# First stage of a four-layer block: input and first MLP products in three rounded parts, and the next group's tile turned inside the last chunk

### What does this kernel compute?

```
h = layernorm(x_normed) * ln_w + ln_b
z, x, B, C, dt = split(h @ in_proj_w.T)          # 256 -> 1288
dt = softplus(dt + dt_bias)
y = ssd_scan(x, dt, -exp(A_log), B, C) + Dp * x  # 8 heads of 64, state 64
y = y * silu(z)
y = y * rsqrt(mean(y * y) + EPS) * norm_w
mamba = y @ out_proj_w.T
mlp = gelu(h @ fc1_w.T + fc1_b) @ fc2_w.T + fc2_b  # 256 -> 1024 -> 256
return mamba + mlp + x_normed
```

### What was edited?

The weights WIN and WF1 and the turned tile HT are each split in two: a high part, rounded to F32R, and a low part, the rest, rounded too. Each float32 product becomes the sum of three F32R products: high by high, high by low, low by high. ScalarE writes the tile twice (HTF in float32, in the place of XNB, and HTH), GpSimd subtracts them to get HTL. The weights are split once, at the start of the stage.

The turn "T" of the next group moves between the turn "GT" of this group's chunk 2 and the outputs of chunk 3; VectorE writes the next H before the last MLP unit; the gate G1 of chunk 3 is computed before its state update. "PAD" moves behind "CUM", so that "Z" begins in the bank that "CUM" used. To make room, LX and LX2 hold two chunks in place of four, and the spreads of chunks 2 and 3 move into the scan; EXPS shares CAT's place, UN that of H. The loop over groups is taken apart into a first, a middle and a last body.

```
-        plan = [("T", k) for k in range(KD)]
-        plan += [("X", c) for c in range(GT)]
+        LEAD = KD
+        plan = [("X", c) for c in range(GT)]
...
-        plan += [("CUM", 0)]
+        plan += [("CUM", 0), ("PAD", 0)]
...
-                  ("O", 0), ("E", 3), ("GT", 1), ("O", 1), ("F2", 3), ("GT", 2), ("O", 2),
-                  ("GT", 3), ("O", 3))]
-        plan += [("PAD", 0)]
+                  ("O", 0), ("E", 3), ("GT", 1), ("O", 1), ("F2", 3), ("GT", 2), ("T", 0),
+                  ("T", 1), ("O", 2), ("GT", 3), ("O", 3))]
...
+        WIN_PARTS = (slice(CX, CC), slice(CC, CEND), slice(CZ, CX))
...                                               # VectorE
+                take(v, i, "PAD", 0)
+                V.memset(PAUSE[:, :], 0.0).then_inc(pp_read[seat[("PAD", 0)] % 2], 1)
...
-                for c in range(GT):
+                def spread(c):
                     n = 2 * N32
+                    if c >= 2:
+                        v.wait_ge(pp_full, LEAD + i * UNITS + seat["E", c - 2] + 1)
...
+                spread(0)
+                spread(1)
...                                               # in carry(c)
                     V.tensor_tensor(Y1[:, :], PY[:, :], XSKIP[c % 2][:, :], ALU.add
                                     ).then_inc(y_used, 1)
+                    if c == GT - 1:
+                        gate(c)
...
                 before(0)
+                spread(2)
                 before(1)
+                spread(3)
                 carry(0)
...
                 projected(1)
+                if not last:
+                    write_h(i + 1)
                 mlp(3)
                 carry(3)
-                if not last:
-                    write_h(i + 1)
                 projected(2)
...
+            for n, cols in enumerate(WIN_PARTS):
+                v.wait_ge(win_high, n + 1)
+                V.tensor_tensor(WINL[:, :, cols], WIN[:, :, cols], WINH[:, :, cols].bitcast(F32),
+                                ALU.subtract).then_inc(win_low, 1)
...                                               # GpSimd
+            def low_part(k):
+                G.tensor_tensor(HTL[:, k, :], HTF[:, k, :], HTH[:, k, :].bitcast(F32),
+                                ALU.subtract).then_inc(ht_low, 1)
...
                 inverse_rms(2)
+                if not last:
+                    for k in range(KD):
+                        read(g, i, "T", k)
+                        low_part(k)
                 inverse_rms(3)
...
+            g.wait_ge(wf1_high, 1)
+            G.tensor_tensor(WF1L[:, :, :], WF1[:, :, :], WF1H[:, :, :].bitcast(F32), ALU.subtract
+                            ).then_inc(wf1_low, 1)
...                                               # ScalarE
+            for cols in WIN_PARTS:
+                A.activation(WINH[:, :, cols], WIN[:, :, cols], ACT.Copy).then_inc(win_high, 1)
+
+            def turned(bank, k):
+                A.activation(HTF[:, k, :], bank[:, :], ACT.Identity, bias=LNB[:, k:k + 1],
+                             scale=LNW[:, k:k + 1])
+                return A.activation(HTH[:, k, :], bank[:, :], ACT.Identity,
+                                    bias=LNB[:, k:k + 1], scale=LNW[:, k:k + 1])
...
+                if first:
+                    a.wait_ge(c_rest, C_REST)
+                    A.activation(WF1H[:, :, :], WF1[:, :, :], ACT.Copy).then_inc(wf1_high, 1)
...
                 square_and_turn(2)
+                read(a, i, "F2", GT - 1)
+                for k in range(KD):
+                    bank, done = take(a, i, "T", k)
+                    turned(bank, k).then_inc(done, 1)
                 square_and_turn(3)
...                                               # TensorE
+                def by_token(kind, at, cols):
+                    w = slice(at, at + cols)
                     for c in range(GT):
+                        t = slice(c * P, (c + 1) * P)
+                        out = put(kind, c)
+                        for k in range(KD):
+                            T.matmul(out[:, 0:cols], HTH[:, k, t], WINH[:, k, w],
+                                     start=(k == 0), stop=False)
+                            T.matmul(out[:, 0:cols], HTH[:, k, t], WINL[:, k, w],
+                                     start=False, stop=False)
+                        pe.wait_ge(ht_low, i * KD + KD)
+                        for k in range(KD):
+                            ins = T.matmul(out[:, 0:cols], HTL[:, k, t], WINH[:, k, w],
+                                           start=False, stop=(k == KD - 1))
+                        ins.then_inc(pp_full, 1)
+
+                def by_column(name, high, low, at):
+                    w = slice(at, at + P)
+                    out = put(*name)
+                    for k in range(KD):
+                        T.matmul(out[:, :], high[:, k, w], HTH[:, k, :], start=(k == 0),
+                                 stop=False)
+                        T.matmul(out[:, :], high[:, k, w], HTL[:, k, :], start=False,
+                                 stop=False)
+                        ins = T.matmul(out[:, :], low[:, k, w], HTH[:, k, :], start=False,
+                                       stop=(k == KD - 1))
                     ins.then_inc(pp_full, 1)
...
                 mlp(3)
                 turn(2)
+                turn_next()
                 outputs(3)
                 project(2)
                 turn(3)
                 project(3)
-                T.transpose(put("PAD", 0)[:, 0:P], IDENT[:, :], IDENT[:, :]).then_inc(pp_full, 1)
```

More of the change, by code:

```diff
@@ L111, in mamba_stage @@
         N32 = GT * HEADS
-        WIN = sb("WIN", [P, KD, CEND])
-        WF1 = sb("WF1", [P, KD, INTER])
+        with nc.sbuf_tensor("mb_WIN", [P, KD, CEND], F32) as WIN:
+            pass
+        WINL = sb("WINL", [P, KD, CEND], F32R)
+        with nc.sbuf_tensor("mb_WF1", [P, KD, INTER], F32) as WF1:
+            pass
+        WF1L = sb("WF1L", [P, KD, INTER], F32R)
+        WINH = sb("WINH", [P, KD, CEND], F32R)
+        WF1H = sb("WF1H", [P, KD, INTER], F32R)
         WF2 = sb("WF2", [P, FC1_TILES, D])
@@ L121, in mamba_stage @@
         IDENTB = sb("IDENTB", [P, P], BF16)
-        LX = sb("LX", [P, N32, P], F32R)
-        LX2 = sb("LX2", [P, N32 // 2, P], F32R)
+        LX = sb("LX", [P, 2, HEADS, P], F32R)
+        LX2 = sb("LX2", [P, 2, HEADS // 2, P], F32R)
         ROWS = sb("ROWS", [P, N32])
         PAIRS = sb("PAIRS", [P, N32 // 2])
-        SIDEF = sb("SIDEF", [P, P])
         SIDE = sb("SIDE", [P, P], F32R)
@@ L150, in mamba_stage @@
         XNB = sb("XNB", [P, GT, D])
+        HTF = (XNB[:, :, :].rearrange("p c d -> p (c d)")
+               .rearrange("p (k x) -> p k x", k=KD))
         H = sb("H", [P, GT, D])
-        HT = sb("HT", [P, KD, GROUP])
+        HTH = sb("HTH", [P, KD, GROUP], F32R)
+        HTL = sb("HTL", [P, KD, GROUP], F32R)
         BT = sb("BT", [P, KV, GROUP])
@@ L166, in mamba_stage @@
         CAT = sb("CAT", [P, 3, N32])
-        EXPS = sb("EXPS", [P, 3, N32])
+        EXPS = CAT
         NEGL = sb("NEGL", [P, N32])
@@ L180, in mamba_stage @@
         G1 = sb("G1", [P, D_INNER])
+        SIDEF = G1[:, 0:P]
         SQ = sb("SQ", [P, D_INNER])
@@ L187, in mamba_stage @@
         U = sb("U", [P, GT, D])
-        UN = sb("UN", [P, GT, D])
+        UN = H
         PP = [pb(f"PP{n}", [P, GROUP]) for n in range(2)]
@@ L199, in mamba_stage @@
         act_prep = sem("act_prep")
+        win_high = sem("win_high")
+        win_low = sem("win_low")
+        wf1_high = sem("wf1_high")
+        wf1_low = sem("wf1_low")
+        ht_low = sem("ht_low")
         x_in = sem("x_in")
@@ L262, in read @@
             u = seat[name]
-            wait(eng, pp_read[u % 2], i * (UNITS // 2) + u // 2 + 1)
+            eng.wait_ge(pp_read[u % 2], LEAD // 2 + i * (UNITS // 2) + u // 2 + 1)
         def take(eng, i, *name):
             u = seat[name]
-            eng.wait_ge(pp_full, i * UNITS + u + 1)
+            eng.wait_ge(pp_full, LEAD + i * UNITS + u + 1)
             return PP[u % 2], pp_read[u % 2]
         PREPARED = 16
+        WIN_PARTS = (slice(CX, CC), slice(CC, CEND), slice(CZ, CX))
+        X_PART, C_PART, Z_PART = 1, 2, 3
         block = ctx.enter_context(nc.Block())
@@ L282, in _ @@
             for dst, src in ((DSK[:, :], d_skip), (TRI[:, :], tri_d), (MASKF[:, :], mask_d),
-                             (ROWS[:, :], rows_d), (PAIRS[:, :], pairs_d), (SIDEF[:, :], side_d),
+                             (ROWS[:, :], rows_d), (PAIRS[:, :], pairs_d), (SIDEF, side_d),
                              (KEEP[:, :], keep_d),
@@ L328, in write_h @@
                 v.wait_ge(rstd, j * 2 + 2)
+                wait(v, x_done, (j - 1) * GT)
                 for c in range(GT):
@@ L391, in body @@
                         ins = V.tensor_tensor(
-                            out[0:n, at, :],
+                            out[0:n, c % 2, :, :],
                             LT[0:n, :].bitcast(F32).unsqueeze(1).to_broadcast([n, k, P]),
```

(123 more changed lines are left out.)

### Where does the old version spend its time?

One profiled execution on the slowest core, in us unless ns is written; L12 is line 12 of the kernel. 1 busy time (PEld: TensorE's weight loads), 2 busy tenths in 40 slices (PEclk: granted clock), 3 DMA queues, 4 the chain that ended last, 5 costly groups with the idle time before them and its releaser, 6 DMA issues. The chain is left out here.

```text
span 2863.0 us, 44741 instructions
## 1 busy us (share of the span) xinstructions
PE 2408.0 (84%) x14174; PEld 1519.7 (53%) x14199; DVE 1523.2 (53%) x3328; ACT 1204.7 (42%) x2488; POOL 781.2 (27%) x1051
## 2 busy tenths in 40 slices
PE   7999999999788899903889999999999444999980
PEld 4676567656665477703453343333433343888870
DVE  4544354445443133365678989899880451222227
ACT  3334333432231112222347878888788221222222
POOL 2333233323326033313340011020110463222222
PEclk9999999999978999956898999999999557999995
DMA  3000000000033022232731313223100521111115
GB/s 125 1 0 0 0 0 0 0 0 0 8 123 102 16 89 88 88 127 84 142 118 24 46 24 46 30 40 46 24 2 1 220 87 60 52 51 51 51 42 176
DMA packets 94226, 156.54 MB, mean 55 GB/s; under 512 B 16664, under 2 KB 65656, under 8 KB 93688
## 3 DMA queue, kind: packets, MB, share of 16 engines
q1 hardware_dynamic: 81048, 119.23, 16.4%
q0 software_dynamic: 13056, 35.73, 3.3%
HBM read 97.96 MB, written 63.27 MB: 56 GB/s over the span
## 5 line engine op out<-in xcount | busy, mean ns | idle before, releaser
L2318 DVE TENSOR_REDUCE at_M<-at_MRING 128x1 f32<-128x512 f32 x1024 | 637.1, 684 | 109.5 <-PE at_MRING L2528 106.4
L2435 ACT ACTIVATE at_PB<-at_RING 128x512 f32<-128x512 f32 x1024 | 555.0, 597 | 106.4 <-PE at_RING L2540 80.3
L2556 PE MATMUL at_PO<-at_PB,at_VS 128*17 128x256 f32 x4096 | 324.7, 389 | 10.9 <-ACT at_OS L2442 10.9
L2540 PE MATMUL at_RING<-at_QS,at_KS 49*128 49x512 f32 x1024 | 278.5, 503 | 6.6 <-DMA at_QS<-shift_rows 6.5
L2528 PE MATMUL at_MRING<-at_KS,at_QS 48*128 48x512 f32 x1024 | 229.7, 416 | 21.5 <-DMA at_KS<-qk_rows 19.1
L2540 PEld LDWEIGHTS at_RING<-at_QS,at_KS 49*128 49x128 f32 x1024 | 111.6, 185 | 209.0 <-ACT at_PB L2435 165.7
L1680 DVE CAST ex_XTH<-ex_PX 128x256 fp32r<-128x256 f32 x75 | 31.8, 425 | 277.8 <-PE ex_PUP L1726 263.4
L2250 POOL TENSOR_TENSOR at_FU<-at_FU,at_BO 128x256 f32<-128x256 f32 x32 | 23.0, 731 | 550.6 <-ACT at_FU L2420 550.6
L2556 PEld LDWEIGHTS at_PO<-at_PB,at_VS 128*17 128x17 f32 x4096 | 69.1, 95 | 195.2 <-ACT at_PB L2435 146.0
L1747 PE MATMUL ex_PY<-moe_WD,ex_HT 128*128 x576 | 136.2, 379 | 0.0
L2528 PEld LDWEIGHTS at_MRING<-at_KS,at_QS 48*128 48x128 f32 x1024 | 109.1, 191 | 44.4 <-DMA at_KS<-qk_rows 19.5
(11 more groups left out here) (306 smaller groups left out, 4827.9 us busy)
## 6 DMA issues: line engine op xcount, KB each, us to landing
ex_XG<-routed_rows SPq DMA_DIRECT2D x156, 128.5 KB, 2.1
cb_GY<-expert_rows SPq DMA_DIRECT2D x32, 512.0 KB, 5.2
at_QS<-qk_rows SPq DMA_DIRECT2D x96, 128.0 KB, 4.6
at_KS<-qk_rows SPq DMA_DIRECT2D x96, 128.0 KB, 7.4
qk_rows<-at_HI SPq DMA_DIRECT2D x16, 512.0 KB, 3.7
qk_rows<-at_LO SPq DMA_DIRECT2D x16, 512.0 KB, 4.5
moe_WU<-in_up SPq DMA_DIRECT2D x8, 1024.0 KB
routed_rows<-in_spare SPq DMA_DIRECT2D x2, 2056.0 KB, 14.4
```

The source lines that it names most:

```text
L2318: V.tensor_reduce(M2[q % 2][:, e, pair, qt, half:half + 1], MRING[u % NM][:, :], AX.X, ALU.max).then_inc(m_read, 1)
L2435: A.activation(PB[(2 * p + e) % PBUF][:, :], take("S", p, e)[:, :], ACT.Exp, scale=SCALE).then_inc(ring_read, 1)
L2540: T.matmul(put("S", p, e)[:, :], KS[rows, 2 * quad + pair, kt * P:(kt + 1) * P], QS[rows, 2 * quad + pair, g * GROUP:(g + 1) * GROUP], sta ...
L2556: ins = T.matmul(PO[32 * j:32 * j + VW, cols], VS[b][:, kt, head * VW:(head + 1) * VW], PB[(4 * step + j) % PBUF][:, cols], start=(kt == 0 ...
```

### How long did it take before?

| | |
|---|---|
| time, median of 3 runs (lowest, highest) | 2854.14 us (2848.45, 2866.42) |
| profiled execution: its time, its span | 2864.97 us, 2863.0 us |
| TensorE busy, whole span | 2408.0 us (84%) |
| VectorE, ScalarE, GpSimd busy, whole span | 1523.2, 1204.7, 781.2 us |

### What did the forecast say?

The prediction took TensorE to bound the first stage; 69 us from products plus 17 from the boundary minus 3 for splitting weights made 83 us off 2854, put down as 2774 us, between 2752 and 2802.

### What happened to the run time?

New time over old: 0.9839, so faster.

The kernel takes 2810.85 us (2810.34 to 2812.22), against 2858.25 us (2848.45 to 2866.42) before: ratio 0.9839, interval 0.9809 to 0.9868. That is 47 us less, where the terms of the forecast came to 83 (which gives 2771 us; 2774 was put down), and it lies outside the forecast range of 2752 to 2802. In the profiled executions, whose spans differ by 53.7 us, the first matmul of the next stage starts at 740.64 us in place of 788.60, so 48.0 us of it lie in the first stage. What follows that matmul is the same code in every kernel here and took 2063.0 to 2074.4 us in the six profiled executions; a few us between whole times show nothing by themselves. The last matmul of the first stage ends at 771.8 us before and at 723.8 after, so the stage was longer than the 735 us given ahead.

What follows compares the result with a forecast made beforehand.

Steps and rivals of the forecast that it cites:

- the 735 us given ahead: Length of the first stage: about 735 us, bound by TensorE.
- The products: First stage, input and first MLP weights: three rounded matmuls for each float32 product, 302.4 us becoming 233, 69 us less.
- The step that failed: Group boundaries: the earlier turn and gate should end most of TensorE's 31 us of waits, 17 us taken as saved.
- X, priced at 15.8 us saved: The X products in all eight groups: 15.8 us of the 69 us forecast for the three-part products.
- the clock would hold up better with fewer gaps: TensorE in the first stage: clock, below 1.00 in three windows, should hold up better with fewer gaps; no separate size.
- The mechanism of the products: 512-column products on TensorE: float32 costs about 0.87 us, three rounded ones 0.69, starting 0.23 us apart.
- The forecast for these units: B and C, Z and F1 in the first stage: 53 us saved by the three-part products.
- The boundary: Where one group of four tiles ends and the next begins: fewer TensorE waits, 17 us saved.
- the Z wait: First Z product waits for the bank VectorE empties after the cumulative sums: perhaps 1 us in each of eight groups.
- The start: First group: splitting the weights costs some 3 us, partly hidden behind the loads.
- The spreads moved into the scan: Two spread steps moved into the scan fall where VectorE waits for TensorE anyway; no cost counted.
- The way in which no gain would have come: Products start 0.3 us apart, not 0.23, and each boundary gains a 3 us wait: time about 2850 us.

### Why was the prediction wrong?

**The main cause.** The products gave most of what they promised, and the reordering of the units took no wait off TensorE, where 17 us were counted for it. The step that failed is that one: it was said that the move would end most of the 31 us of waits at the group boundaries, and they were 30.9 us before and 31.9 after, for other banks. X, priced at 15.8 us saved, failed with it, in part for the same reason. The change saved 47.9 us of the first stage; 45.5 of that are B, C, Z and F1, in which TensorE is held up by hardly anything but its own matmuls. With the reorder alone, all products left in float32, the kernel was about 10 us faster (ratio 0.9965, 0.9949 to 0.998) and its waits still 29 us: what it gained was TensorE's clock, 1.00 throughout where it had been 0.96, 0.96 and 0.98 in three windows, which is 8 us. A group at full clock took 93.4 us before and 93.5 with the reorder alone. It was said that the clock would hold up better with fewer gaps; it did, but the sum of the gaps hardly fell, so why it did stays open.

**The mechanism of the products was right.** It was said that a float32 product of 512 columns costs 0.87 us and three rounded ones 0.69. The rounded ones start 0.23 us apart, so that was right. In "FP8 and Floating Point Precision", TensorE Precision Notes, the Trainium skill says that true float32 takes four passes through the array; the trace comes near that, with two records of 0.43 us, 0.86 together, 3.7 times the 0.23 of one rounded matmul. The forecast for these units was 53 us and they gave 45.5. About half of the gap is that 0.87 was busy time, in which the drain of the last matmul counts: from start to start it is 0.86. The other half is that three rounded ones took 0.70 us on average (67.2 us for B and C, 45.4 for Z and 90.0 for F1 by itself, 288 products).

**X was the worst term: 15.8 us forecast, 0.7 in groups 2 to 8.** Two things failed. Of the 50.4 us that X took before, some 6.3 went to a lower rate: X ran 5.51 us in five groups, 7.20 in two, where the granted clock fell to between 0.78 and 0.88 for 20 us, and 8.46 in the first, where the first eight of its records (two to a matmul) started 0.65 us apart in place of 0.33. A gain in matmuls was reckoned on time that was not all matmuls. And X now comes straight after the last projection, earlier than VectorE is ready for it: VectorE still takes the moments of U, the group's sum (1.41 us for the statistics alone), before it copies X out of the two banks. TensorE waits up to 1.0 us for that in each group. With the moments put after those copies, and H (the normed tile of the next group) and one projection moved too, X took 31.2 us in place of 40.0 in groups 2 to 8, and the kernel 2795.43 us (ratio 0.977, 0.9739 to 0.98).

**The boundary: 17 us forecast, 7.3 measured, about half of that the clock.** It was said that turning the next tile behind the last chunk, and gating early, would end most of the 31 us of waits, with 1 us a group left for the last turn and 1 for the first Z product. The waits named (for the gated chunk and for the turned tile, 16.9 us) did go, and the Z wait came to 0.7 us. But the other 14.0 us had been waits for banks that VectorE empties, and these grew: the turn waits 1.4 us for a bank that VectorE empties only after writing H, and the last projection 1.5 us for one that it empties only after the state update. The forecast counted the waits that a move ends without asking which instruction stands ahead of the next one in VectorE's queue. VectorE, busy half of the time, still set the times at which banks came free. The clock's share is that of the projections: before, in the three groups whose last part met the lower clock, they took 9.4 to 10.0 us in place of 8.4, 4.2 us together, and after the change one group lost 1.0 in that way. With VectorE's work put in another order, as above, all waits at the boundaries came to 20.6 us in place of 31.9, though one was pushed on and not ended.

**What the reorder was good for was not in the prediction.** With the three-part products in the old order, the kernel was 27 us faster (ratio 0.9904, 0.9872 to 0.9937), not 47: X waited 24.4 us in seven boundaries for the two ScalarE copies and the GpSimd subtraction of its tile, against 8.0 us for the single copy before, and the clock was 0.94 to 0.98. The split makes a longer chain from turn to product, and the reorder hides it. So the two parts of the change do not add up: about 10 and 27 us alone, 47 together.

**The start: 3 us forecast, 5.9 measured.** The split of the weights was taken to be partly hidden. But while GpSimd subtracts for 4.67 us to get the low part of the MLP weights, VectorE's scaling of the output weights takes 5.39 us in place of 1.13, and the copies of X stand behind it. With that subtraction begun only after the scaling, in one run, the scaling took 1.13 us and the stage ended 4.8 us earlier.

**The spreads moved into the scan cost nothing,** as was said: outside the units named above the stage takes 310.9 us against 311.2.

The way in which no gain would have come, products spaced 0.3 us apart and 3 us more at each boundary, did not occur: the spacing held at 0.23, and the waits of all seven boundaries together grew by 1.0 us.

### What carries over to other kernels?

When an engine's wait is to be moved or ended, look up what stands ahead of the releasing instruction in its engine's queue at the new time; an engine that is half idle still releases banks in its own order. A row's busy time is a good price for a cheaper operation only after the stretches at a lower clock, and the drain of the pipeline, are taken out. Splitting an operand lengthens the chain in front of the product, so it pays in full only where that chain runs behind other work.

### What did the runs show of the hardware that was not expected?

VectorE can be stopped by GpSimd for as long as GpSimd's instruction lasts. Four scalings of 128x256 took 5.39 us beside a GpSimd subtraction of 4.67 us and 1.13 us without it; in the run with VectorE's work in another order, the same subtraction (4.54 us) fell on a cast of 128x128, which took 4.55 us in place of 0.22. The four writes of H took 1.38 us before the change, and 3.82 us when moved beside four GpSimd instructions. The Trainium skill, "SBUF — State Buffer", Who interferes with whom, says that the two engines share a pair of ports, and that when VectorE runs in a mode that uses both of its pairs, the engine that issues first has the shared pair for its whole instruction and the other is blocked. The traces agree with the blocking: one of the four scalings lasted 4.60 us, nearly all of GpSimd's 4.67, and the other three some 0.34 each. In which mode VectorE's instructions ran, no run here shows.
